# Routing and slot tables per chunk beside the gathers, expert tiles opened by running counts

### What does this kernel compute?

```python
xn = layernorm(x)
g  = relu(layernorm_affine(segment_sum(norm * (xn @ gW.T)[src], dst) + gb))   # graph convolution
x  = x + g + mixer(xn)                 # linear attention and an MLP of hidden width 768
z  = layernorm(x)
p  = softmax(z @ Wr + br)              # 8 experts, hidden width 1024
top_p, top_idx = top_k(p, 2)
w  = top_p / top_p.sum(-1)
out = x + sum_j w_j * expert[top_idx_j](layernorm(z))
```

### Which lines change?

Softmax, choice of the experts, counts, places and slot tables are made per chunk, at steps of the loop that PICKED, COUNTED, PLACED and GATHERED name, instead of for all tiles after the loop. Places are no longer sorted by expert over all tokens: each expert has a running count, and when a chunk fills an expert's open tile, new tiles are opened behind those opened so far. The number of expert tiles, 56, stays. TensorE counts with 128 x 8 products per tile (`count`) and makes the chunk's part of the slot tables (`place`); VectorE adds the parts up (`add_slots`). The one-hot buffers move from the mixer's residual rows to x2s and x2T. Chunk 3 (tiles 15 to 19) is turned, normed and routed at earlier steps, and the loop gets three more steps. The diff, cut to its core (`place` of the first part is TensorE's, the second VectorE's):

```diff
-    END = G + 2
+    END = G + 5
...
     TURNED = {16: (0, 1), 17: (2, 3), 18: (4, 5), 19: (6, 7), 32: (8, 9), 36: (10, 11), 37: (12, 13), 38: (14,),
-              45: (15, 16), 46: (17, 18), 47: (19,), 50: (20, 21, 22), 52: (23, 24)}
-    LIMITS = ((16, 6), (19, 8), (32, 10), (36, 15), (45, 20), (50, 23))
-    NORMED = {25: 0, 33: 1, 39: 2, 47: 3, 50: 4, 52: 5}
-    ROUTED = {28: 0, 36: 1, 42: 2, 49: 3, 51: 4, 53: 5}
+              41: (15, 16), 42: (17, 18), 43: (19,), 50: (20, 21, 22), 52: (23, 24)}
+    LIMITS = ((16, 6), (19, 8), (32, 10), (36, 15), (41, 19), (43, 20), (50, 23))
+    NORMED = {25: 0, 33: 1, 38: 2, 44: 3, 50: 4, 52: 5}
+    ROUTED = {27: 0, 35: 1, 40: 2, 46: 3, 51: 4, 53: 5}
+    PICKED = {28: 0, 36: 1, 41: 2, 47: 3, 52: 4, 54: 5}
+    COUNTED = {29: 0, 37: 1, 42: 2, 48: 3, 52: 4, 54: 5}
+    PLACED = {30: 0, 38: 1, 43: 2, 49: 3, 53: 4, 55: 5}
...
+                if g_ in PICKED:
+                    c = PICKED[g_]
+                    n = CHUNKS[c][1]
+                    act.wait_ge(lg_shifted, c + 1)
+                    s.activation(pr[:, 0:n, :], lg[:, 0:n, :], ACT.Exp).then_inc(pr_ready, 1)
...
+            def banks_read(g_):
+
+                placed = [c for at, c in COUNTED.items() if at < g_ and c < NCH - 2]
+                if placed:
+                    pe.wait_ge(marks_made, placed[-1] + 1)
+                added = [c for at, c in PLACED.items() if at < g_ and c < NCH - 2]
+                if added:
+                    pe.wait_ge(slots_added, added[-1] + 1)
+
+            def count(c):
+
+                n = CHUNKS[c][1]
+                pe.wait_ge(picked, c + 1)
+                b = 6 if c < NCH - 2 else c - NCH + 4
+                for u in range(n):
+                    for w in range(u + 1):
+                        mm(bank[b][:, u * E:(u + 1) * E], (before if w == u else ones)[:, :], taken[:, w, :], start=(w == 0), stop=(w == u))
+                for u in range(n):
+                    ins = mm(bank[b][:, CHUNK * E:CHUNK * E + E], ones[:, :], taken[:, u, :], start=(u == 0), stop=(u == n - 1))
+                ins.then_inc(counted, 1)
+
+            def place(c, g_):
+
+                n = CHUNKS[c][1]
+                if c < NCH - 2:
+                    pe.wait_ge(turned, sum(at <= g_ for at, _ in PAIRS))
+                    pe.wait_ge(lg_ready, sum(at <= g_ for at in ROUTED))
+                pe.wait_ge(marks_made, c + 1)
+                b = 7 if c < NCH - 2 else c - NCH + 6
+                for i in range(n * TOPK):
+                    ins = mm(bank[b][:, 0:PARTS_S * W], hot_r[c][:, i, :], marks[c][:, i, :, :].rearrange("p q w -> p (q w)"),
+                             start=(i == 0), stop=(i == n * TOPK - 1))
+                ins.then_inc(marks_used, 1)
...
-            pe.wait_ge(rt_dve, 2)
-            taken = tmpr.rearrange("p t e -> p (t e)")
-            mm(bank[2][:, 0:T * E], before[:, :], taken, start=True, stop=True).then_inc(rt_pe, 1)
-            mm(bank[3][:, 0:T * E], ones[:, :], taken, start=True, stop=True).then_inc(rt_pe, 1)
-
+                if g_ in COUNTED:
+                    count(COUNTED[g_])
+                if g_ in PLACED:
+                    place(PLACED[g_], g_)
...
+            def over(a, n):
+                return a.unsqueeze(1).to_broadcast([P, n, E])
+
+            def pick_first(c):
+
+                n = CHUNKS[c][1]
+                a = slice(0, n)
+                dve.wait_ge(lg_ready, c + 1)
+                if c:
+                    dve.wait_ge(pr_ready, c)
+                step(v.tensor_reduce(r1[:, a], lg[:, a, :], AX_X, ALU.max))
+                step(v.tensor_tensor(lg[:, a, :], lg[:, a, :], r1[:, a].unsqueeze(2).to_broadcast([P, n, E]), ALU.subtract))
+                dve.sem_inc(lg_shifted, 1)
+                step(v.scalar_tensor_tensor(near[:, a, :], lg[:, a, :], 0.0, over(io16[:, :], n), ALU.is_lt, ALU.add))
+                step(v.tensor_reduce(r2[:, a], near[:, a, :], AX_X, ALU.min))
+                step(v.tensor_tensor(m1[:, a, :], over(io16[:, :], n), r2[:, a].unsqueeze(2).to_broadcast([P, n, E]), ALU.is_equal))
+
+            def pick_second(c):
+
+                t0, n = CHUNKS[c]
+                a = slice(0, n)
+                r = slice(0, n * TOPK)
+                dve.wait_ge(pr_ready, c + 1)
+                if c:
+                    dve.wait_ge(counted, c)
+                v.tensor_reduce(w1c[:, a], pr[:, a, :], AX_X, ALU.max)
+                step(v.scalar_tensor_tensor(pos[:, a, :], m1[:, a, :], -2.0, pr[:, a, :], ALU.mult, ALU.add))
+                step(v.tensor_reduce(w2c[:, a], pos[:, a, :], AX_X, ALU.max))
+                step(v.tensor_tensor(near[:, a, :], pos[:, a, :], w2c[:, a].unsqueeze(2).to_broadcast([P, n, E]), ALU.is_lt))
+                step(v.tensor_tensor(near[:, a, :], near[:, a, :], over(io16[:, :], n), ALU.add))
+                step(v.tensor_reduce(r2[:, a], near[:, a, :], AX_X, ALU.min))
+                step(v.tensor_tensor(m2[:, a, :], over(io16[:, :], n), r2[:, a].unsqueeze(2).to_broadcast([P, n, E]), ALU.is_equal))
+                if t0 + n == T:
+                    v.tensor_scalar(m1[:, n - 1, :], m1[:, n - 1, :], valid[:, :], None, ALU.mult)
+                    step(v.tensor_scalar(m2[:, n - 1, :], m2[:, n - 1, :], valid[:, :], None, ALU.mult))
+                v.tensor_tensor(taken[:, a, :], m1[:, a, :], m2[:, a, :], ALU.add).then_inc(picked, 1)
+                v.tensor_copy(vals[:, r, 0].rearrange("p (t j) -> p t j", j=TOPK), iota_f[:, t0:t0 + n].unsqueeze(2).to_broadcast([P, n, TOPK]))
+                v.tensor_scalar(vals[:, r, 1], iotap[:, :].to_broadcast([P, n * TOPK]), 1.0, None, ALU.add)
+                step(v.tensor_tensor(r1[:, a], w1c[:, a], w2c[:, a], ALU.add))
+                step(v.reciprocal(r1[:, a], r1[:, a]))
+                wgt_tj = wgt[:, r].rearrange("p (t j) -> p t j", j=TOPK)
+                v.tensor_tensor(wgt_tj[:, :, 0], w1c[:, a], r1[:, a], ALU.mult)
+                step(v.tensor_tensor(wgt_tj[:, :, 1], w2c[:, a], r1[:, a], ALU.mult))
+                step(v.tensor_copy(vals[:, r, 2], wgt[:, r]))
+                step(v.tensor_copy(wgt_hi[:, r], vals[:, r, 2]))
+                step(v.tensor_tensor(wgt[:, r], wgt[:, r], wgt_hi[:, r], ALU.subtract))
+                step(v.tensor_scalar(vals[:, r, 3], wgt[:, r], LOW, None, ALU.mult))
+
+            def place(c):
+
+                t0, n = CHUNKS[c]
+                m = n * TOPK
+                a = slice(0, n)
+                dve.wait_ge(counted, c + 1)
+                dve.wait_ge(x3_ready, c + 1)
+                b = 6 if c < NCH - 2 else c - NCH + 4
+                rank = bank[b][:, 0:n * E].rearrange("p (t e) -> p t e", t=n)
+                step(v.tensor_tensor(C_NEXT, C_NOW, bank[b][:, CHUNK * E:CHUNK * E + E], ALU.add))
+                step(v.tensor_scalar(tl_i[:, :], C_NEXT, float(P - 1), None, ALU.add))
+                step(v.tensor_scalar(tl_i[:, :], tl_i[:, :], 7, None, ALU.logical_shift_right))
+                step(v.tensor_copy(O_NEXT, tl_i[:, :]))
+                v.scalar_tensor_tensor(NEAR, O_NOW, float(P), C_NOW, ALU.mult, ALU.subtract)
+                step(v.tensor_tensor(NEW, O_NEXT, O_NOW, ALU.subtract))
+                step(v.tensor_tensor_scan(INCL, ones[:, 0:E], NEW, 0.0, ALU.mult, ALU.add))
+                step(v.scalar_tensor_tensor(BASE, INCL, opened[:, :], NEW, ALU.add, ALU.subtract))
+                v.tensor_tensor(PLACE, BASE, O_NOW, ALU.subtract)
+                step(v.tensor_tensor(STEP, CUR, BASE, ALU.subtract))
+                v.tensor_scalar(STEP, STEP, 1.0, float(P), ALU.add, ALU.mult)
+                step(v.scalar_tensor_tensor(PLACE, PLACE, float(P), C_NOW, ALU.mult, ALU.add))
+                v.tensor_tensor(pos[:, a, :], rank, over(PLACE, n), ALU.add)
+                step(v.tensor_tensor(near[:, a, :], rank, over(NEAR, n), ALU.is_lt))
+                step(v.tensor_tensor(near[:, a, :], near[:, a, :], over(STEP, n), ALU.mult))
+                step(v.tensor_tensor(pos[:, a, :], pos[:, a, :], near[:, a, :], ALU.add))
+                v.tensor_tensor(m1[:, a, :], m1[:, a, :], pos[:, a, :], ALU.mult)
+                step(v.tensor_tensor(m2[:, a, :], m2[:, a, :], pos[:, a, :], ALU.mult))
+                v.tensor_reduce(pos_c[:, a, 0], m1[:, a, :], AX_X, ALU.add)
+                step(v.tensor_reduce(pos_c[:, a, 1], m2[:, a, :], AX_X, ALU.add))
+                if t0 + n == T:
+                    step(v.tensor_scalar(pos_c[:, n - 1, :], pos_c[:, n - 1, :], shift[:, :], None, ALU.add))
+                step(v.tensor_copy(pos_w[:, 0:m], pos_c[:, a, :].rearrange("p t j -> p (t j)")))
+                v.tensor_scalar(pos_a[:, 0:m], pos_w[:, 0:m], P - 1, None, ALU.bitwise_and)
+                step(v.tensor_scalar(pos_w[:, 0:m], pos_w[:, 0:m], 7, None, ALU.logical_shift_right))
+                v.tensor_copy(rem_b[:, 0:m], pos_a[:, 0:m])
+                step(v.tensor_copy(win_b[:, 0:m], pos_w[:, 0:m]))
```

(156 more changed lines are left out.)

68 lines of the change are left out of this document (18 added, 50 removed).

### What did one profiled run look like?

One profiled execution on the slowest core, in us unless ns is written; L12 is line 12 of the kernel. 1 busy time (PEld: TensorE's weight loads), 2 busy tenths in 40 slices (PEclk: granted clock), 3 DMA queues, 4 the chain that ended last, 5 costly groups with the idle time before them and its releaser, 6 DMA issues.

```text
span 1170.4 us, 25539 instructions
## 1 busy us (share of the span) xinstructions
PE 873.6 (75%) x7703; PEld 711.7 (61%) x7704; DVE 663.5 (57%) x1699; ACT 386.0 (33%) x976; POOL 580.7 (50%) x539
## 2 busy tenths in 40 slices
PE   5884753688776699699594651499999999999993
PEld 4883632356565488477473440277777777777782
DVE  5882334457474757837747538745555555555551
ACT  1250133212132423423421120054444454444551
POOL 0005777777777777777777200123333334433321
PEclk9997865779888779789788755599999999999996
DMA  9214777778658543534537151122233323332324
GB/s 201 74 62 136 263 273 237 244 220 275 197 177 318 148 118 117 153 110 118 150 109 262 58 195 70 35 39 54 54 58 58 58 54 57 57 61 54 54 44 129
DMA packets 91194, 150.76 MB, mean 129 GB/s; under 512 B 25191, under 2 KB 65214, under 8 KB 91071
## 3 DMA queue, kind: packets, MB, share of 16 engines
q0 software_dynamic: 30720, 69.24, 24.0%
q1 hardware_dynamic: 59808, 80.30, 20.8%
q10 hardware_dynamic: 606, 0.45, 0.3%
HBM read 115.87 MB, written 37.28 MB: 131 GB/s over the span
## 4 chain that ended last, share of the span: by engine, by line
PE 56%; DVE 16%; issue 8%; POOL 8%; ACT 6%; DMA 5%; DVEq 0%; POOLq 0%; SPq 0%; ACTq 0%
PE bank L1092 16%; PE bank L1104 13%; POOL wall L600 8%; PE bank L899 6%; PE bank L978 4%; PE bank L988 3%; PE bank L844 2%; DMA wall<-in_L_ffn_W 2%; PE bank L1073 2%; PE bank L1032 2%; PE bank L957 2%; PE bank L1008 2%; DVE wall L1339 1%; DMA wall<-h_table,wall 1%; DVE xn L1597 1%
## 5 line engine op out<-in xcount | busy, mean ns | idle before, releaser
L600 POOL DMA_INDIRECT wall<-h_table,wall x416 | 430.0, 1034 | 154.2 <-issue 153.3
L1092 PE MATMUL bank<-acc,wall 128*128 128x128 f16 x2688 | 340.0, 223 | 0.7 <-issue 0.5
L1104 PE MATMUL bank<-wall,acc 128*128 x1344 | 323.9, 277 | 2.8 <-DVE acc L1645 2.2
L1092 PEld LDWEIGHTS bank<-acc,wall 128*128 x2688 | 223.1, 97 | 46.1 <-issue 1.7
L617 POOL DMA_INDIRECT y_sum<-acc,dest_i x56 | 89.4, 1596 | 229.8 <-DVE acc L1654 149.6
L899 PE MATMUL bank<-wall 128*128 128x256 f16 x832 | 130.8, 325 | 84.7 <-DVE wall L1323 42.3
L814 ACT ACTIVATE acc<-bank,acc 128x128 f32<-128x128 f32 x448 | 121.9, 383 | 184.1 <-PE bank L1092 183.8
L899 PEld LDWEIGHTS bank<-wall 128*128 128x128 f16 x832 | 93.7, 116 | 117.4 <-issue 48.5
L1104 PEld LDWEIGHTS bank<-wall,acc 128*128 128x128 f16 x1344 | 131.0, 98 | 8.7 <-issue 3.3
L1332 DVE SCALAR_TENSOR_TENSOR acc<-bank,mhi,acc 128x256 f32 x52 | 25.1, 483 | 176.1 <-PE bank L899 145.1
L610 POOL DMA_INDIRECT xn<-x_rows,take_i x56 | 59.0, 1054 | 126.3 <-DVE take_i L1616 110.4
(11 more groups left out here) (296 smaller groups left out, 1172.6 us busy)
## 6 DMA issues: line engine op xcount, KB each, us to landing
wall<-in_L_ffn_W SPq DMA_DIRECT2D x32, 512.0 KB, 6.6
w_pair<-wall SPq DMA_DIRECT2D x32, 512.0 KB, 3.4
wall<-w_pair SPq DMA_DIRECT2D x16, 1024.0 KB, 11.7
acc<-in_L_ffn_b SPq DMA_DIRECT2D x56, 128.0 KB, 3.0
wall<-h_table,wall POOLq DMA_INDIRECT x416
h_table<-wall SPq DMA_DIRECT2D x5, 640.0 KB, 5.3
out_x<-y_sum SPq DMA_DIRECT2D x1, 3125.0 KB, 11.9
xtile<-in_x SPq DMA_DIRECT2D x24, 128.0 KB
```

What stands on the lines that cost most here:

```text
L600: g.indirect_dma_start(ring[:, g_ % SLOTS * GT + j, :], None, table, bass.IndirectOffsetOnAxis(ap=src_i[:, e:e + 1].bitcast(U32), axis=0)) ...
L1092: ins = mm(bank[2 * a + m // 4][:, m % 4 * P:(m % 4 + 1) * P], pairs[:, e, k, wh, m * P:(m + 1) * P], xeT[a][xh][:, k * P:(k + 1) * P], st ...
L1104: ins = mm(bank[4 + a][:, 0:D], h_pair[a][xh][:, m * P:(m + 1) * P], pairs[:, e, K + m * D // BLK, wh, m * D % BLK:m * D % BLK + D], start ...
```

### What were the times without the change?

| what | value |
|---|---|
| median of 3 runs | 1170.74 us (1169.18 to 1175.55) |
| the profiled execution, its own time | 1172.32 us |
| its span in the trace | 1170.4 us |
| busy TensorE, matmul (share of the span) | 873.6 us (75%) |
| busy VectorE | 663.5 us (57%) |
| busy ScalarE | 386.0 us (33%) |
| busy GpSimd | 580.7 us (50%) |
| the chain that ended last, by engine | TensorE 56%, VectorE 16%, issue 8%, GpSimd 8%, ScalarE 6%, DMA 5% |

### What happened to the run time?

Run time went up by 5.9%.

The change makes the kernel slower: 1244.89 us median (four runs, 1236.82 to 1249.77) against 1173.14 us before, a ratio of 1.0588 with a 95% interval of 1.0543 to 1.0633 (the quotient of the two medians is 1.061). In what follows one point of ratio, one per cent of the time before, is about 11.8 us, so the loss is about 69 us. The experiments ran beside fresh runs of the kernel before (medians 1176.72 and 1178.17 us); so they are compared with the changed kernel by the ratios, and not by the medians. The profiled execution of the changed kernel is the fastest of its four runs (1236.82 us, span 1235.0 us), so that the loss read from the traces (64.6 us between the two spans) comes out a little small, and so does what an experiment gave back; what an experiment cost comes out too large.

What follows compares the result with a forecast made beforehand. Gathers held back by a ring of four groups were to bound the loop: 25 to 40 us added at its end against 27 us saved after it, about 6 us slower, 1176 us, range 1146 to 1196 us.

Steps and rivals of the forecast that it cites:

- two terms near 30 us: Whole kernel: 25 to 40 us added at the end of the loop against 27 us saved after it, about 6 us slower.
- the loss per chunk: Loop: each chunk's routing costs 10 to 16 us of pace, from VectorE's steps and TensorE's counting, placing and waiting.
- spare time of the loop: Loop: undisturbed it needs 6.75 us a step against 10.7 us a gather group, so it can catch up on added work.
- The ring: Loop from step 40: four groups allow about 31 us of lag; further stalls hold back the gathers, which cannot catch up.
- The tail: Last router logits to first expert gather: VectorE's 48 us alone shrinks by about 27 us, leaving the last two-tile chunk.
- the 6 us allowed for chunk 4: Just ahead of the last chunk: placing chunk 4 there costs some 6 us, counted against the saving.

### Why was the prediction right in its direction and wrong in its size?

The direction was right: slower, because the routing was moved into a loop that cannot hide it. The forecast was 6 us slower, with 1196 us as the upper bound; it is about 69 us. The 6 us were the difference of two terms near 30 us, so that the sign came out right owes something to luck.

**The main cause.** VectorE's routing work of the first four chunks, about 61 us of busy time added to the loop, is paid about in full, and TensorE's fp32 counting on top of it. With VectorE's placing of those chunks left out the kernel took 1201.2 us, about 44 us less than the changed kernel; with the one-hots of the placing made twice (19 us more of VectorE), 1262.7 us, about 15 us more; with the counts in bf16 it took 1220.6 us, about 25 us less. The new steps for turning and norming, put alone into the kernel before, cost about 7 us. Against these stands a tail that is 21.6 us shorter. The traces show where the time went. A step is counted from one window addition of VectorE (its adding of a group's sums to the accumulators) to the next, and the lengths of the four steps with each kind of work are added up (us):

| steps with | new steps alone | changed kernel | counts in bf16 | placing left out | one-hots twice |
|---|---|---|---|---|---|
| choosing (28, 36, 41, 47) | 33.1 | 50.3 | 50.4 | 52.9 | 52.3 |
| counting (29, 37, 42, 48) | 32.4 | 46.7 | 27.6 | 49.7 | 48.0 |
| placing (30, 38, 43, 49) | 43.9 | 93.3 | 93.8 | 53.5 | 111.9 |
| the other 11 steps | 144.2 | 142.0 | 146.0 | 139.0 | 146.3 |

Placing makes its steps 49 us longer, choosing 17 us, counting 14 us, and the other steps are about as long. Placing was left out by an edit and counting made cheap by another, and the time went from their steps; choosing was not run by itself, and its 17 us stand on the comparison alone.

**Why nothing hides it.** In the loop TensorE and VectorE go step by step, each a step or so ahead of the other. In a step with counting TensorE sets the pace: in step 29 of the changed kernel, with the counts of chunk 0, it is busy 10.4 of 10.4 us and VectorE 5.4 us. In a step with placing VectorE does (17.3 of 18.4 us in step 30), and TensorE runs dry (11.1 us). A busy share of 62% before (152.8 of 248.4 us) looked like room, but the idle time lay in other steps than the new work: with the new steps alone VectorE was idle 101 us of the loop (152.2 of 253.5 us busy), but only 12 us of them in the four steps to which the 46 us of placing went (32.0 of 43.9 us busy). That a longer look-ahead would bring the two together was not tried. Removing TensorE's 40 us of waits for the marks, with VectorE's work left as it was, gave back only 9 us: the waits came back as waits for the mixer tile and the next group's one-hot. Part of the price is the clock: the granted clock over the loop fell from 0.83 to 0.76, a mean of stretches at 0.5 (1.2 GHz) and at 1.0 (2.4 GHz), and the same 368 group products took 67.5 us in place of 56.7 us. No run separates this part from the rest.

**The step that failed: the loss per chunk.** The prediction put 10 to 16 us of lost pace on a chunk, took part of it as hidden in spare time of the loop, and so put 25 to 40 us on chunks 0 to 2 with the earlier norming of chunk 3. The routing of chunks 0 to 2 cost 63 us, 21 us a chunk, and the new steps 5 us. For the routing of chunk 3, which also lies in the loop, the prediction had no term; it cost 16 us. Together that is the loop's 83.9 us. The work was priced about rightly (17 us of VectorE and 7 us of TensorE a chunk; measured 16 and 7.6 us); what was wrong is that part of it would be hidden. The spare time was taken from an undisturbed step, 6.75 us, against 10.7 us for a group of gathers; but the loop before needed 248.4 us for 23 steps, 10.8 us each, so over the whole loop nothing was spare.

**The ring.** The prediction let the ring of four groups set the price: added stalls hold back the gathers, which cannot catch up. The gathers were held back, by 71 us, but in the changed loop the trace has no wait of TensorE for one of them. The loop itself was late, and its lateness was the price.

**The tail.** It was said to shrink by about 27 us, 33 us behind the last router logits against 6 us for the placing of chunk 4 ahead of them. It shrank by 21.6 us: behind the last logits by 33.4 us, as forecast, but from step 50 to these logits it got 11.8 us longer (43.7 to 55.5 us), about twice the 6 us allowed for chunk 4.

**Total work.** Cutting the tables by chunk cut the cost of a step far less than its size: 0.37 us with 200 elements a partition before, 0.20 us with 40 after:

```profile
709.34 0.37 DVE L1528 TENSOR_TENSOR m<-iota_f,r 128x200 f32<-128x200 f32 x1
```

```profile
457.11 0.20 DVE L1598 TENSOR_TENSOR pos<-pos,near 128x40 f32<-128x40 f32 x1
```

From step 27 to the first request for expert rows VectorE is busy 260 us in place of 215 us. The Trainium skill ("VectorE: DVE Perf Modes", the section on the TRN2 errata) says that such an instruction, with its source in SBUF, the on-chip memory, pays a fixed cost whatever its size; the trace agrees, by the two figures just given: a straight line through them leaves about 0.16 us at no elements, an estimate. The Trainium skill also says ("Perfetto Trace Analysis", Optimization Strategy) that interleaving stretches with different most-contended engines may help; the stretches were interleaved here, and the measurement says 69 us slower.

### What carries over to other kernels?

Where two engines go through a loop in step, a busy share under 100% is not room: ask in which steps the idle time lies, and whether the look-ahead can carry new work to them. If it cannot, price added work at its full time, and compare it with the serial time that it replaces after adding the fixed cost of every small instruction that the splitting multiplies. A wait that is new in the profile may only be the first place at which lateness shows; take it away alone before building on it.

### What did the runs show of the hardware that I had not expected?

Products of 8 columns are not cheap in fp32: each is two instructions where bf16 needs one, and they follow each other more slowly. The 20 products of one chunk took 5.9 us (442.0 to 447.8 us) in the changed kernel and 0.66 us (442.25 to 442.91 us) in bf16. In the same counts the granted clock was 1.00 up to 445.1 us and 0.50 (1.2 GHz) from there on, and most of the fp32 instructions took 256 ns before that and 361 ns behind it.

Work on an engine that was idle a third of the loop cost about its own length: 19.4 us more of VectorE made the four steps that it stood in 18.6 us longer. The granted clock of TensorE over the loop was 0.73 in that run, in place of 0.76.
